# Later scatters on GpSimd, index work ahead of the first block, and a router handed on a step later

**Profiler page.** The page is one execution under the profiler, slowest core; times in us unless marked ns, Lnnn a source line. Parts: engine busy times, 40 slices in busy tenths (PEclk is TensorE's granted clock), DMA queues, the critical chain, the costliest instruction groups (busy, mean ns, idle before and its releaser), DMA issues.

```text
span 984.7 us, 16572 instructions
## 1 busy us (share of the span) xinstructions
PE 848.9 (86%) x5289; PEld 532.8 (54%) x5289; DVE 680.1 (69%) x2043; ACT 481.3 (49%) x1337; POOL 484.9 (49%) x508
## 2 busy tenths in 40 slices
PE   6679999899999898999999999999857175989784
PEld 3335566566666556566566666676657032435352
DVE  2786978857786979899888799632122556676863
ACT  5456545633455755757666566454213143243230
POOL 4660741777477777777775737772000522202110
PEclk9767999769957969779787685575559577999898
DMA  8110321112111111111111101163116100000000
GB/s 255 31 38 17 56 45 27 26 42 48 20 27 31 30 27 30 27 32 30 27 31 24 26 17 31 29 169 90 40 36 170 43 1 0 1 1 11 11 12 11
DMA packets 57717, 39.91 MB, mean 41 GB/s; under 512 B 25408, under 2 KB 48672, under 8 KB 57504
## 3 DMA queue, kind: packets, MB, share of 16 engines
q1 hardware_dynamic: 40608, 21.82, 8.6%
q0 software_dynamic: 14336, 15.72, 7.8%
q10 hardware_dynamic: 2688, 1.31, 0.5%
HBM read 33.31 MB, written 5.54 MB: 39 GB/s over the span
## 4 chain that ended last, share of the span: by engine, by line
PE 66%; DVE 15%; ACT 8%; issue 6%; DMA 2%; POOL 1%; SPq 1%; DVEq 0%; ACTq 0%; POOLq 0%
PE psX L762 7%; PE psI L603 6%; PE psK L678 5%; PE psK L690 5%; PE psP L745 5%; PE psP L734 5%; PE psP L752 4%; PE psS L721 4%; PE psS L724 3%; PE psS L1625 3%; DVE G L1800 2%; ACT R L837 2%; PE psM L664 2%; DVE SC L1046 2%; POOL R L1446 1%
## 5 line engine op out<-in xcount | busy, mean ns | idle before, releaser
L578 POOL DMA_INDIRECT G<-key_rows,idx x368 | 362.4, 985 | 166.8 <-issue 108.9
L963 ACT ACTIVATE PT<-psP 128x256 f32<-128x256 f32 x128 | 48.7, 380 | 191.2 <-PE psP L752 189.0
L603 PE MATMUL psI<-kiT,qiT 64*128 64x512 f32 (+5 forms) x320 | 107.9, 677 | 15.4 <-ACT R L837 15.4
L678 PE MATMUL psK<-cst,G 128*96 128x128 f32 x368 | 79.8, 356 | 7.3 <-ACT KT L939 3.9
L1046 DVE SCALAR_TENSOR_TENSOR SC<-R,w_i,SC 128x512 f32<-128x512 f32 (+5 forms) x120 | 78.5, 654 | 9.2 <-ACT R L837 6.2
L931 ACT ACTIVATE PR<-PR,rinv 128x208 f32<-128x208 f32 x128 | 58.4, 456 | 52.8 <-DVE rinv L1247 52.7
L1239 DVE CUSTOM_DVE_ANT_0 S<-psS,cst 128x208 f32<-128x208 f32 x128 | 47.1, 368 | 48.6 <-PE psS L724 48.5
L1076 DVE MAX8 top<-SC 128x8 f32<-128x128 f32 (+15 forms) x64 | 78.4, 1225 | 2.1
L1078 DVE FIND_INDEX8 idxf<-top,SC 128x8 uint32<-128x128 f32 (+15 forms) x64 | 78.2, 1222 | 0.0
L837 ACT ACTIVATE R<-psI 128x512 f32<-128x512 f32 (+5 forms) x160 | 71.0, 492 | 2.6 <-PE psI L603 2.6
L1454 POOL TENSOR_SCALAR rstd<-mv 128x4 f32<-128x4 f32 x12 | 3.1, 258 | 138.5 <-DVE mv L1772 138.5
(11 more groups left out here) (326 smaller groups left out, 1756.5 us busy)
## 6 DMA issues: line engine op xcount, KB each, us to landing
G<-key_rows,idx POOLq DMA_INDIRECT x368, 2.5
rtmp<-idx_rows SPq DMA_DIRECT2D x24, 128.0 KB
xslots<-zrow SPq DMA_DIRECT2D x4, 320.0 KB, 8.9
SC<-xslots SPq DMA_DIRECT2D x8, 160.0 KB
yslots<-SC ACTq DMA_DIRECT2D x8, 160.0 KB, 2.8
V<-val_rows SPq DMA_DIRECT2D x15, 80.0 KB
xr<-in_x SPq DMA_DIRECT2D x1, 1024.0 KB, 8.9
qiT<-in_w_gate SPq DMA_DIRECT2D x4, 256.0 KB, 4.3
```

The source lines that it names most:

```text
L578: pool.indirect_dma_start(ring[o % RING][:, g % GPB, DR:], None, key_rows, bass.IndirectOffsetOnAxis(ap=idx[:, t, g:g + 1], axis=0),).then ...
L603: pe.matmul(psI[i][:, 0:w], lhs, kiT[64 * i:64 * i + 64, CH * c:CH * c + w], start=True, stop=True).then_inc(s["i_mm"], 1)
L678: mm = pe.transpose(psK[0:KW, P * j:P * (j + 1)], ring[ring_order(n) % RING][:, j, :], ident)
```

**Old kernel.**

| | before |
|---|---|
| time, median of 3 runs | 986.27 us |
| time of the profiled execution | 986.65 us |
| its span | 984.7 us |
| TensorE (PE) busy | 848.9 us, 86% |
| VectorE (DVE) busy | 680.1 us, 69% |
| ScalarE (ACT) busy | 481.3 us, 49% |
| GpSimd (POOL) busy | 484.9 us, 49% |
| chain that ended last | PE 66%, DVE 15%, ACT 8%, issue 6% |
| mean granted clock of TensorE | 0.778 |

**Reference program.**

```
I = sum over 4 index heads of w_h * relu(q_i @ k_i.T)         # one score for each query and key
I = inf on the 64 local keys, -inf on later keys
idx = top_k(I, 96)                                            # 64 local ones and 32 chosen ones
key, value = (c_kv @ W_uk)[idx], (c_kv @ W_uv)[idx]
key_r = pope((x @ W_kr)[idx], angle of the rank in the list)
attn = softmax((q_c . key + q_r . key_r) * scale) @ value
x = layernorm(x + attn @ W_out)
logits = x @ w_router; top1 = argmax(softmax(logits))
pos = running count of tokens with the same expert            # 80 slots for each expert
buf[top1 * 80 + pos] = x                                      # the scatter; the excess is dropped
x = layernorm(x + expert(buf)[slot] * gate)
```

**Change tried.** The scatter of tile t comes behind the gathers of tile t+6 on GpSimd, where it came behind those of tile t+4. `START_ROOM` goes from 0.25 to 1.1, so that the plan places more index items ahead of block 0 and fewer in each later step. The index products of tile 1 come right behind those of tile 0, ahead of the projections of the later chunks. On VectorE the projection's addition, the normalization and the placement come behind the index items of their step; the router's work on TensorE, VectorE and ScalarE, and the running count, come one step later.

```diff
 LAG_S, LAG_M, LAG_E, LAG_R, LAG_N, LAG_T, LAG_W = 1, 2, 3, 4, 5, 6, 7
+LAG_SCATTER = 6
...
-START_ROOM = 0.25
+START_ROOM = 1.1
...
     plan, done_at, _ = lay(level)
     pairs = {}
-    for t in range(1, NT):
+    for t in range(2, NT):
...
-                    if t == 4:
+                    if t == LAG_SCATTER:
                         pool.wait_ge(s["zslots"], 64)
-                    if t >= 4:
-                        scatter(pool, t - 4)
-                for t in range(NT - 4, NT):
+                    if t >= LAG_SCATTER:
+                        scatter(pool, t - LAG_SCATTER)
+                for t in range(NT - LAG_SCATTER, NT):
                     scatter(pool, t)
...
-                for u in range(2):
-                    index_pair(0, u)
+                for t in range(2):
+                    for u in range(2):
+                        index_pair(t, u)
...
                         if b == 3:
                             x1_transpose(st - 2)
-                        if b == 4:
+                        if b == 5:
                             router(st - 2)
-                        if b == 6:
+                        if b == 7:
                             cumulate(st - 2)
...
                         for u in range(2):
                             relu_pair(0, u)
+                for u in range(2):
+                    relu_pair(1, u)
                 for c in range(1, CHUNKS):
                     projected(c)
...
                     if 0 <= st - 2 < NT:
-                        if b == 1:
+                        if b == 2:
                             norm_scale(st - 2)
...
                     if 0 <= st - 2 < NT:
-                        if b == 1:
-                            add_and_stats(st - 2)
-                        if b == 2:
-                            normalize(st - 2)
-                        if b == 5:
+                        if b == 6:
                             route(st - 2)
-                        if b == 7:
-                            place(st - 2)
                     for kind, t, i in index_steps.get(n, ()):
...
                             topk_step(t, i)
+                    if 0 <= st - 2 < NT:
+                        if b == 1:
+                            add_and_stats(st - 2)
+                        if b == 2:
+                            normalize(st - 2)
+                        if b == 7:
+                            place(st - 2)
```

**Estimate beforehand.** The prediction took VectorE's order of work to bound the start and TensorE the block loop. From 986.3 us, 2 gained at the start, 6 gained in the loop and 2 lost to the later scatter gave about 980, range 969 to 992.

**After the run.** Slower: a run takes 1.2% more time than it did.

The change makes the kernel slower by about 1%. Its median is 995.81 us (984.32 to 998.78, 10 runs) against 983.21 us (978.09 to 988.05, 10 runs) for the kernel before, a ratio of 1.0116 with a 95% interval of 1.0079 to 1.0153. On another chip, later, it was 990.97 us against 985.47 us, a ratio of 1.0072 (1.0032 to 1.0111).

What follows compares the result with a forecast made beforehand.

Steps and rivals of the forecast that it cites:

- Step 1: Before the first block: half of about 11 us of moved index work fills VectorE waits; the first block begins 5 us later.
- Step 2: From the first block to 100 us: blocks freed of index work win back about 7 us of TensorE's idle time.
- net of 2 us gained: Start up to 100 us: about 7 us of TensorE idle time won back against a 5 us later first block.
- Step 3: In the block loop: of VectorE's 26.8 us waiting for the output projection, some 6 us reach the path as gain.
- Step 4: Near the loop's end: tile 13's normalization waits for a scatter now behind later gathers, 2 us lost.
- slower side: Start and late loop: first block 11 us later, only 3 won back, late scatter costs 6, no loop gain: 1000 us.

**Why the prediction was wrong.**

The prediction was 980 us, slightly faster than the 986.3 us it started from, with a range of 969 to 992 us; the kernel took 995.81 us and the one before 983.21 us. In a second timing on another chip it took 990.97 us, inside the range, but again slower than the kernel before (985.47 us), where faster was forecast.

**The main cause.** TensorE does the same matmuls but spends longer at its low clock, 1.2 GHz. The clearest row is blocks 104 to 120 of the loop: TensorE idles 0.9 us in them before and after, and they take 70.7 us before, with the clock high for 10 us, and 76.2 us in a profile of the changed kernel in which the clock never rises there. That is 5.5 of the 8.9 us between the two profiled spans. Over the whole of that profile TensorE is busy 860.7 us against 848.9 and idle 132.9 us against 135.8. The timed runs point the same way, with each run's span split by its mean granted clock as a share of 2.4 GHz: the mean span is 7.1 us longer, of which span times (1 - clock) has 6.1 ± 2.9 us (222.2 against 216.1) and span times clock 1.1 ± 1.6 us (767.3 against 766.2). The prediction read the 0.50 in the late windows, but had no term for the clock: it took it as given for the kernel, where it turned out to be what changed.

The low clock need not be the whole of it. Runs of one kernel with more low-clock cost have less span times clock, so the small 1.1 us can hide a wait: at the same mean clock of 0.782 three runs of the changed kernel have spans of 986.9 to 987.5 us and two of before 979.7 and 983.1 us. And in the first profile of the changed kernel, 4.5 us longer than before, TensorE is busy 2.5 us longer and idle 2.0 us longer. How the loss divides between the two is not settled.

**Which part brings it.** The start of the change does not: index work of tiles 1 to 3 ahead of the first block, alone, gave 984.53 us against 983.66 (ratio 1.0012). The rest alone gave 993.82 us (ratio 1.0109, four runs). Within the rest no single part carries it: the router a step later, the normalization behind the index items, and the later scatters, each alone, gave 1.004, 1.007 and 1.006, each with 4 to 7 us more span times (1 - clock) and within 0.8 us the same span times clock. No two of them were tried together. A kernel with none of the change and 1.7 us of extra TensorE work in one block gave 0.9989, so not every shift of the timing does it. Why these edits leave TensorE longer at the low clock stays open.

**Step 1: half of the index work moved ahead of the loop fills waits of VectorE, and the first block comes 5 us later.** It came 12.3 us later (up to some 3 us of this is the difference between executions: with an unchanged start it came at 64.0 us in one and 67.1 us in another). VectorE's idle time between 25 and 75 us fell only from 11.9 to 9.5 us: the new items need index products from TensorE and copies from ScalarE, and those were put ahead of the first query projection (9.3 us from the first product to the projection instead of 2.45). Idle time of one engine was counted as room, though what it waited for lay on two others.

**Step 2: the first blocks win back 7 us of TensorE's idle time by 100 us.** They won back nothing by then: the delay was 12.4 us at block 8 and 13.6 us at block 24. It was all won back by block 48. Two errors cancelled, and it is luck that the prediction's net of 2 us gained is close to the 0.9 us lost that the start alone showed.

**Step 3: 6 of the 26.8 us that VectorE waited for the output projection are won, because its index work now comes first.** None were; beside the missing term for the clock, this is the term of the sum that failed. That wait fell to 3.3 us, but VectorE's waits for the router, the running count, the root of the normalization and the scores grew, and the five together went from 57.0 us to 59.1. With the normalization moved alone the wait for the projection fell to 8.2 us, the one for the scores rose by 18.1, the sum was 58.0 us, and the kernel took 985.66 us against 980.19. TensorE, busy 516.1 of 540 us before, had 23.9 us idle there (the prediction said some 30) and was busy 517.8 of them after. VectorE's wait for the projection was not what held it.

**Step 4: the later scatter of tile 9 holds tile 13's normalization, 2 us lost.** The wait is real, its price is not. With the scatters alone moved, that normalization stood for 6.10 us and started 2.5 us after the scatter was issued, while TensorE was busy for all 16.00 us around it. The prediction's slower side, 1000 us, had the same stall costing 6 us on TensorE and 8 us lost at the start, of which the start alone lost 0.9; it came near the measured time with the wrong mechanism.

**What to carry to other kernels.**

Here the engine that bounds the loop was over 95% busy, and shorter waits of another engine bought nothing; first ask how much idle time the bounding engine has left in that very stretch. When a neutral-looking reordering moves the time by a per cent, look at the granted clock before looking for a new wait: compare the same blocks before and after by TensorE's busy and idle time, and the timed runs by their mean clock. Span times clock and span times (1 - clock) are a first sign only, as they trade against each other between runs of one kernel. And before counting an engine's idle time as room for moved work, check that the inputs of that work can arrive there without standing ahead of something that others wait for.

**What the runs showed of the hardware.**

Full use of TensorE did not bring the high clock. In one run of the changed kernel TensorE was busy 99.13 of 100 us from 600 to 700 us, at a granted clock of 0.50 throughout, and with all but the start of the change the low level lasted 160 us on end, from 585 to 746 us (the last part of it behind the loop, where TensorE is less busy). The Trainium skill (page "TensorE: Matmul & The Clock Gate", section "What's actually happening") lists the high level for an array that is busy and the low one for an idle array; here the trace does not agree, since an array that the profile shows as busy stayed at the low level, and the measurement decides.

The clock was highest in the tiles in which TensorE executes other matmuls, and not in the fullest ones. Before, the mean clock was 0.96 and 0.92 over the blocks of tiles 1 and 2 and 0.94 over those of tile 4, whose keys are selected by one-hot matmul, and between 0.50 and 0.93 over every other tile, whose keys are transposed; after the change it was 0.92, 0.93 and 0.92 against 0.50 to 0.89. TensorE was idle for 1.3 us of the 80 us of tiles 1 and 2 before, and for 0.9 us of the 71 us of tiles 13 and 14, where the clock was 0.57. No run varied this alone, so it is a pointer and no cause.

The clock differs between runs of one kernel, and the span with it: over the 25 runs of the kernel before on one chip the mean clock lay between 0.773 and 0.791 and the span between 976.2 and 991.7 us, with a correlation of 0.88 between the span and span times (1 - clock). Even with ten runs a side the intervals of the ratios here reach 0.3 to 0.4% to either side.
